# First-layer biases added by ScalarE in the accumulator bank instead of through a product with the second layer's weights

**Trace summary.** One profiled execution on the slowest core, in us unless ns is written; L12 is line 12 of the kernel. 1 busy time (PEld: TensorE's weight loads), 2 busy tenths in 40 slices (PEclk: granted clock), 3 DMA queues, 4 the chain that ended last, 5 costly groups with the idle time before them and its releaser, 6 DMA issues. The chain is left out here.

```text
span 84.6 us, 1157 instructions; the slowest of 8 cores (81.8 to 84.6 us)
## 1 busy us (share of the span) xinstructions
PE 69.2 (82%) x402; PEld 55.9 (66%) x402; DVE 65.1 (77%) x148; ACT 28.4 (34%) x59; POOL 42.2 (50%) x41
## 2 busy tenths in 40 slices
PE   4990869998988039999999995999999999999200
PEld 1320658987756037238899882898889999999200
DVE  2317597799999998119799798799943997999980
ACT  6000319478410804700946991202250000032000
POOL 0033378479800650410498658446398926336720
PEclk9999655799999955589999999999999999999965
DMA  1698999950000000000000000000000000000363
GB/s 27 171 267 206 295 332 336 351 217 24 0 0 0 0 0 8 0 0 0 4 0 0 0 0 0 8 0 0 0 0 0 0 0 8 0 0 0 124 236 136
DMA packets 2917, 5.82 MB, mean 69 GB/s; under 512 B 224, under 2 KB 2400, under 8 KB 2784
## 3 DMA queue, kind: packets, MB, share of 16 engines
q1 hardware_dynamic: 2912, 5.75, 21.7%
HBM read 4.70 MB, written 1.05 MB: 68 GB/s over the span
## 5 line engine op out<-in xcount | busy, mean ns | idle before, releaser
L307 POOL TENSOR_TENSOR hm_lo<-hm,hm_hi 128x512 fp32r<-128x512 f32 (+1 forms) x10 | 13.5, 1362 | 14.0 <-ACT hm_hi L419 14.0
L882 PE MATMUL ps_bank<-xm_hi,w_hi 128*128 128x512 f32 x20 | 9.2, 460 | 0.0
L834 PE MATMUL ps_bank<-w_hi,hm_hi 128*128 128x256 f32 x32 | 9.2, 287 | 0.0
L419 ACT ACTIVATE hm_hi<-hm 128x512 fp32r<-128x512 f32 (+1 forms) x10 | 6.1, 627 | 9.2 <-DVE hm L604 9.2
L834 PE MATMUL ps_bank<-w_lo,hm_hi 128*128 128x256 f32 x32 | 9.0, 281 | 0.0
L834 PE MATMUL ps_bank<-w_hi,hm_lo 128*128 128x256 f32 x32 | 9.0, 280 | 0.0
L740 DVE SCALAR_TENSOR_TENSOR x_sb<-z,z_rstd,x_sb 128x256 f32<-128x256 f32 x8 | 7.0, 915 | 1.8 <-issue 1.5
L884 PE MATMUL ps_bank<-xm_hi,w_lo 128*128 128x512 f32 x20 | 8.4, 420 | 0.0
L291 POOL TENSOR_TENSOR xm_lo<-xm,xm_hi 128x512 fp32r<-128x512 f32 x4 | 5.4, 1380 | 5.2 <-ACT xm_hi L401 5.2
L870 PE MATMUL ps_bank<-xn 128*128 128x256 f32 (+1 forms) x32 | 8.0, 401 | 0.0
L870 PEld LDWEIGHTS ps_bank<-xn 128*128 128x128 f32 x32 | 6.9, 244 | 0.9
(11 more groups left out here) (144 smaller groups left out, 173.9 us busy)
## 6 DMA issues: line engine op xcount, KB each, us to landing
w_sb<-w SPq DMA_DIRECT2D x2, 640.0 KB, 11.3
attn_w_sb<-attn_w SPq DMA_DIRECT2D x1, 1280.0 KB, 14.5
x_sb<-x SPq DMA_DIRECT2D x4, 256.0 KB, 6.1
late_sb<-late SPq DMA_DIRECT2D x1, 935.0 KB, 11.0
out<-x_sb SPq DMA_DIRECT2D x3, 256.0 KB, 2.2
out<-x_sb SPq DMA_DIRECT2D x2, 128.0 KB, 1.8
early_sb<-early SPq DMA_DIRECT2D x1, 73.0 KB, 2.4
```

The lines of the kernel that those rows point to most:

```text
L307: nc.gpsimd.tensor_tensor(hm_lo[g][0:r, j, :], hm[0:r, m % SLOTS, :], hm_hi[g][0:r, j, :].bitcast(F32), ALU.subtract).then_inc(hm_lo_ready, 1)
L419: nc.scalar.activation(hm_hi[g][0:r, j, :], hm[0:r, m % SLOTS, :], ACT.Copy).then_inc(hm_hi_ready, 1)
L834: last = mm(ps, a, r, start=(i == 0 and not started), stop=(i == len(todo) - 1 and ended))
L882: mm(ps_h[n][:, :], w1_hi[:, c, chunk(j)], xm_hi[:, g, c, :], start=(c == 0), stop=False)
```

**Timings so far.**

| | us |
|---|---|
| three runs, median (lowest to highest) | 86.95 (86.39 to 87.28) |
| profiled execution, span of its slowest core | 84.6 |
| spans of the eight cores | 81.8 to 84.6 |
| busy on the slowest core: TensorE, VectorE, GpSimd, ScalarE | 69.2, 65.1, 42.2, 28.4 |
| `bias_products` on TensorE, 20 products of 128x256, from 34.34 us | 3.44 |
| idle of TensorE before `route(0)`, waiting for VectorE's choice | 3.7 |
| idle of TensorE before `head_spread`, waiting for VectorE's `second` | 1.0 |
| `maps` on TensorE, start | 44.51 |

**Reference program.**

```python
xn = layernorm(x)
# attention without softmax, so it is one 256x256 map per head block, then a group norm
# feed-forward part with nine paths, one of them chosen for each token:
xm = tap[0] * xn[:-1] + tap[1] * xn + tap[2] * xn[+1]          # mix along the tokens
h = einsum('bsd,pdm->bspm', xm, W1) + b1                        # 9 paths of 64 features
paths = einsum('bspm,pmd->bspd', h, W2) + b2
scores = tanh(xm @ Wo1 + bo1) @ Wo2 + bo2
y = paths[argmax(scores)]                                       # one path per token
out = x + attention(xn) + layernorm(xn + y) * gamma + beta
```

**Patch.**

`bias_products` and its blocks go. `add_bias(n)` on ScalarE adds b1 to block n in place in its accumulator bank, and `mask` waits for it instead of for the block. Ten such adds are placed in ScalarE's list. `path_biases` then needs only b2. `router(1)` and `hidden(3)` move up in their lists, `mix(1)` moves ahead of the sums and the first choice on VectorE, and `constants` moves behind the first mask.

```diff
+            def add_bias(n):
+                g, j = ORDER[n]
+                r = DM if j == LAST else P
+                act.wait_ge(h_ready, n + 1)
+                nc.scalar.activation(ps_h[n][0:r, :], ps_h[n][0:r, :], ACT.Identity,
+                                     bias=b1_col[0:r, j:j + 1]).then_inc(biased, 1)
...                                          # ScalarE's list
             router(0)
+            add_bias(0)
+            add_bias(1)
             mixed_high(1, 0)
             mixed_high(1, 1)
+            add_bias(2)
             gram_upper()
+            router(1)
+            add_bias(3)
             choices(0)
             gram_lower()
             hidden_high(0)
-            router(1)
             read(ps_chain, gram_v[:, :, :], gram_v_done, gram_v_ready)
             hidden_high(1)
             hidden_high(2)
+            add_bias(4)
             w2_high()
             choices(1)
+            add_bias(5)
             read(ps_map, map_[:, :, :], map_done, map_ready)
             hidden_high(3)
             read(ps_chain, mapT[:, :, :], mapT_done, mapT_ready)
+            hidden_high(4)
+            add_bias(6)
             attention_high(0)
-            hidden_high(4)
             hidden_high(5)
+            add_bias(7)
             attention_high(1)
             hidden_high(6)
             hidden_high(7)
+            add_bias(8)
             hidden_high(8)
+            add_bias(9)
             hidden_high(9)
...                                          # VectorE
             def path_biases():
-                dve.wait_ge(bias_done, 1)
+                dve.wait_ge(late_in, 16)
                 hi, lo = slice(DM, RK), slice(RL, RL + E)
                 for r in (hi, lo):
-                    last = nc.vector.tensor_tensor(path_bias[r, :], ps_bias[r, 0:D], b2[r, :], ALU.add)
+                    last = nc.vector.tensor_copy(w2_hi[r, LAST, :], b2[r, :])
                 link(last)
...                                          # mask(m)
-                dve.wait_ge(h_ready, n + 1)
+                dve.wait_ge(biased, n + 1)
...                                          # VectorE's list
             token_sum()
+            mix(1)
             dve.wait_ge(late_in, 16)
-            bias_blocks()
-            constants()
             sum_parts()
-            mix(1)
             choose(0)
             mean_value()
             path_rows(0)
             mask(0)
+            constants()
             mask(1)
             path_biases()
...                                          # TensorE's list
             hidden(2)
+            hidden(3)
             route(0)
             gram_transpose()
-            hidden(3)
-            bias_products()
             gram_values()
```

More of the change, by code:

```diff
@@ L36, in columns @@
     early = places([("ident", P), ("bq", DC), ("gnw", DC), ("gnb", DC), ("tap", 3 * DC), ("b1", NJ), ("bo1", 1)])
-    late = places([("path_of", NJ * E), ("feature_rank", NJ), ("rank", E), ("part_rows", 1), ("bo2", E), ("wo2", E),
+    late = places([("feature_rank", NJ), ("rank", E), ("part_rows", 1), ("bo2", E), ("wo2", E),
                    ("b2", D), ("rows", 2 * D), ("head_mask", P), ("head_mean", P), ("beta", D), ("out_b", D),
@@ L90, in block_kernel @@
         wqkvT, wq, outwT = attn_w_sb[:, :, 0:3 * D], attn_w_sb[:, :, 3 * D:4 * D], attn_w_sb[:, :, 4 * D:5 * D]
-        b1_blocks = sb("b1_blocks", [P, NJ, E])
-        path_bias = sb("path_bias", [P, D])
         ident_bf = sb("ident_bf", [P, P], BF16)
@@ L105, in block_kernel @@
             part(early_sb, early_at, n) for n in ("ident", "bq", "gnw", "gnb", "tap", "b1", "bo1")]
-        path_of, feature_rank, rank, part_rows, bo2, wo2, b2, rows, head_mask, head_mean, beta, out_b, gamma = [
+        feature_rank, rank, part_rows, bo2, wo2, b2, rows, head_mask, head_mean, beta, out_b, gamma = [
             part(late_sb, late_at, n) for n in (
-                "path_of", "feature_rank", "rank", "part_rows", "bo2", "wo2", "b2", "rows", "head_mask",
+                "feature_rank", "rank", "part_rows", "bo2", "wo2", "b2", "rows", "head_mask",
                 "head_mean", "beta", "out_b", "gamma")]
@@ L187, in block_kernel @@
         ps_value = bank[3]
-        ps_bias = bank[3]
         ps_mask = bank[7]
@@ L203, in block_kernel @@
         (var_ready, rstd_ready, x_shift_ready, xn_even_ready, xn_odd_ready, t_ready, xnT_ready, center_ready, xm_ready,
-         xm_hi_ready, xm_lo_ready, w1_hi_ready, w1_lo_ready, w2_hi_ready, w2_lo_ready, w2_last_ready, b1_ready, bias_done,
+         xm_hi_ready, xm_lo_ready, w1_hi_ready, w1_lo_ready, w2_hi_ready, w2_lo_ready, w2_last_ready, biased,
          path_bias_ready, prep_ready) = [sem(n) for n in (
@@ L207, in block_kernel @@
              "center_ready", "xm_ready", "xm_hi_ready", "xm_lo_ready", "w1_hi_ready", "w1_lo_ready",
-             "w2_hi_ready", "w2_lo_ready", "w2_last_ready", "b1_ready", "bias_done", "path_bias_ready", "prep_ready")]
+             "w2_hi_ready", "w2_lo_ready", "w2_last_ready", "biased", "path_bias_ready", "prep_ready")]
         (h_ready, router_ready, scores_done, choice_ready, route_done, chosen_ready, masked, hm_hi_ready,
@@ L540, in mix @@
                                                    ALU.mult, ALU.add).then_inc(xm_ready, 1)
[L542 to L546, removed]
             def constants():
@@ L556, in path_biases @@
             def path_biases():
-                dve.wait_ge(bias_done, 1)
+                dve.wait_ge(late_in, 16)
                 hi, lo = slice(DM, RK), slice(RL, RL + E)
                 for r in (hi, lo):
-                    last = nc.vector.tensor_tensor(path_bias[r, :], ps_bias[r, 0:D], b2[r, :], ALU.add)
+                    last = nc.vector.tensor_copy(w2_hi[r, LAST, :], b2[r, :])
                 link(last)
[L563 to L566, removed]
+                nc.vector.tensor_tensor(w2_hi[lo, LAST, :], b2[lo, :], w2_hi[lo, LAST, :].bitcast(F32),
                                         ALU.subtract).then_inc(path_bias_ready, 1)
@@ L853, in transposes @@
                 last.then_inc(t_ready, 1)
[L855 to L865, removed]
             def gram_tile(t):
@@ L1017, in query_sums @@
             def query_sums():
-                pe.wait_ge(path_bias_ready, 1)
+                pe.wait_ge(v_parts_ready, 1)
                 for m in range(DC):
```

**Estimate beforehand.** The prediction took the kernel to be bound by a chain through all engines, with TensorE nearly gapless from 31 to 70 us. It summed 86.95 + 3.1 + 0.9 to about 91, predicting 90.9 us, range 88.0 to 93.5.

**Effect.** New time over old: 1.106, so slower.

The changed kernel takes 95.45 us (median of 5 runs, 94.19 to 97.34) against 86.95 us (5 runs, 86.27 to 90.44). The ratio is 1.106 (95% interval 1.095 to 1.117); it compares only executions in which neither group of four cores lagged (fast ones), which is why it isn't the ratio of the two medians, and the profiled execution, whose groups differ by 1.0 us, isn't among them. The profiled execution spans 92.0 us on its slowest core and 89.4 us on its fastest.

What follows compares the result with a forecast made beforehand.

Steps and rivals of the forecast that it cites:

- the two waits: Before quadratic_form, fifth add holds map reads: 2.3 us later; before head_spread, sixth add ahead of attention_high(0): TensorE idles about 5 us.
- the clock: Behind the wait before head_spread, a lower clock slows hidden(7) and the first ffn products: 1 to 2 us, 0.9 net.
- the vanished early gap: TensorE's old 3.7 us wait for routing, followed by granted clock 0.60 for 6.3 us; its removal offsets the clock loss.
- The step: Second group's maps start 3.7 us earlier, not 6 or 7: 20 products (3.44 us) go, routing comes earlier, VectorE's constants later.
- The sum: Up to head_spread: 2.3 before quadratic_form, plus 4.5 (attention_low(0) ends 6.6 after its start, before 2.1), minus 3.7: 3.1 us later.

**Why the prediction had the direction right and the size wrong.**

The prediction was 90.9 us (88.0 to 93.5), 4.0 us more than before; the kernel took 95.45 us, 8.5 us more.

**The main cause.** The kernel became 8.5 us slower because work was put ahead of the attention's chain in lists that engines go through in order, not because of what the bias adds cost by themselves. Two of the ten adds wait for a late block and hold up results that were ready; `hidden_high(4)`, `mix(1)` and `router(1)` with the third add were moved ahead of pieces of the chain too. With all ten adds kept and only five places in ScalarE's and VectorE's lists changed, the kernel took 84.21 us, against 85.94 us for the kernel before on the same chip and about 95.1 us for the changed one at its ratio of 1.106. The changed kernel wasn't run again on that chip, so the 10.9 us between the two rest on the ratio. Of them the three late places (the fifth add ahead of the map reads, the sixth add and `hidden_high(4)` ahead of `attention_high(0)`) are 6.5 us, since putting them right gave 88.59 us. The two early places (`mix(1)` ahead of `sum_parts`; `router(1)` and the third add ahead of `choices(0)` and `gram_lower`) are the other 4.4 us. The sixth add alone, swapped with `attention_high(0)`, took the kernel to 90.83 us, 4.3 us less, and is the largest single piece that was measured.

**Right: the two waits.** The prediction read from the lists that the fifth add would hold up the map reads by 2.3 us and that the sixth would leave TensorE idle for about 5 us before `head_spread`. The trace has 2.02 and 5.00 us there, on every core, with ScalarE standing still for 2.61 and 4.00 us just ahead of the adds on the slowest core.

**Right in kind: the clock.** It said that the clock would fall behind the wait before `head_spread`. It did: the granted clock was 0.50 from 56.4 to 63.0 us. The prediction gave this 1 to 2 us, and 0.9 us net of what the vanished early gap no longer costs. The stretch from `head_spread` to `output_map` grew from 7.84 us to 9.4 us on five cores and 10.8 us on three, the slowest among them: 1.5 and 3.0 us, and 2.2 us by the medians of the two starts. The gain expected from the vanished gap didn't show, since the clock fell behind one of the two new early waits on six of the eight cores as well. The term was too small.

**Wrong: what the reordering holds up was put at nothing.** The prediction had the second group's `maps` start 3.7 us earlier. By the median of the cores they start 2.05 us earlier. The step took the saving from the products that go and from a first choice that comes sooner, charged only VectorE's constants against it, and didn't look at what the same reordering puts in front of others. The constants cost little (1.2 us on the slowest core, where they took 3.3). `mix(1)` now runs ahead of `sum_parts`, so `centre_gram` waits 1.8 us where it waited 0.3. `router(1)`, the third add and `choices(0)` run ahead of `gram_lower`, so `gram_values` waits 1.9 us. Thus `route(0)`, the first routing, starts at 29.86 us where it started at 29.79, although its own wait of 3.7 us is gone (three cores ran at half clock behind the wait before `centre_gram`); `gram_values` starts 3.7 us earlier, about what the removed products took; and 1.6 us of that is lost again up to `maps`, on three cores behind a half clock and on five with a wait of 0.74 us for VectorE's second choice. With the early places put right, the first wait gone and the second at 0.7 us, the maps started another 4.2 us earlier and the kernel was 4.4 us faster.

**Wrong: full clock up to `head_spread`.** The sum used 3.6 us from the start of the quadratic form to the end of `hidden(6)`. On seven of eight cores the eight products ran at half clock behind the 2.0 us wait, 3.5 instead of 1.97 us. With a tile of zeros multiplied in the waits they took 1.97 us again, and the stretch from the quadratic form to `head_spread` was 4.0 us longer than before the change, by the wait alone. Without the zeros it was 5.6 us longer on the median core. The forecast was 4.5 us: the wait was 0.5 us too large in it and 1.6 us of low clock were missing.

**Missed: a third move in ScalarE's list, and the tail.** `hidden_high(4)` went ahead of `attention_high(0)`. The sixth add hid it, and with both adds put right TensorE still waited 3.75 us on the median core. With this move taken back too, 2.65 us were left on five cores, behind one VectorE operation of 2.4 to 2.6 us. Further on, the read of the output map stands behind the last rounding, which waits for the last mask and the last add: from the start of `output_map` to VectorE's use of the map it was 2.7 us and is 3.4 us, and 0.7 us is what the rest of the span grew by. That it comes from this read alone wasn't tried.

**The account.** By the medians of the starts, and with a forecast of 4.0 us, missing are 1.5 us up to the quadratic form (forecast 1.4 us earlier, measured 0.07 later), 0.7 us up to `head_spread`, 1.3 us up to `output_map` and 0.7 us behind it. Together that gives 8.2 us, and the median span grew by 8.1.

**What hangs on the choice of core.** The prediction was read from the slowest core, whose quadratic form began at 48.12 us; the other seven began between 45.25 and 47.91 us. Slowest core against slowest core, `maps` start 3.9 us earlier (44.51 to 40.62), as forecast, `head_spread` starts 3.75 us later (forecast 3.1), and most of the miss then lies behind `head_spread`: 3.0 instead of 0.9 us up to `output_map`, and 0.7 us behind it. So how much is missing before `maps` depends on the cores compared. That the clock terms and the tail were too small doesn't, and that the early places cost 4.4 us is measured by itself.

The rival, that the adds cost the 8.5 us by themselves, falls. Ten adds are about 6.5 us of ScalarE's time, and with them the kernel is 2.7% faster than before once five places in the lists are put right. What the adds cost net of the 20 products that they replace wasn't tried; the whole change, better ordered, is worth 1.7 us.

**What to carry to other kernels.**

In a list that an engine works through in order, an instruction can cost what it waits for and not only what it takes: a 0.66 us add that waits for a matrix product belongs behind everything whose inputs are ready. For each instruction that a diff adds or moves, write down when its input comes and who waits for what stands behind it, and do so for the moved ones as carefully as for the new ones. Each new wait of TensorE should then be priced with the clock behind it (here 1.6 us each behind waits of 2.0 and 5.0 us on the median core), and read over all cores, since the slowest sets the time.

**What the runs showed of the hardware that was not expected.**

**A small VectorE operation can take five times as long.** On all eight cores of the changed kernel either `w2_last_low` or `path_rows(1)` took 2.4 to 2.5 us, where they took 0.42 and 0.48 us before, and each time it ran during GpSimd's `w2_low` and ended 0.3 us after it (on the slowest core 41.24 to 43.66 us, `w2_low` 40.99 to 43.38 us). Before the change neither of the two ran during `w2_low`. With the late places put right this operation stands directly ahead of what `head_spread` waits for. That GpSimd is the cause wasn't tested, but the two go together on every core.

**An add in the bank isn't cheaper than a copy out of it.** It took 0.66 us for 128x512, while the plain copies of the same size from a bank to SBUF (`gram_v`, the maps) took 0.59 to 0.60 us. The Trainium skill, page "ScalarE: Activation LUTs", section "Step-by-step: what each stage is for", calls the accumulator the lower-latency destination. No run here changes the destination alone, so this doesn't decide it, but it shows no such saving.
